# Local attention on TensorE: whole-tile scores with transposes, against scores of 32 queries x 48 keys and values in column groups

## Chip, cores and metric

One Trainium2 chip, all 8 cores, no exchange between them. The metric is the device time of the slowest core in microseconds, as the median of several runs. Core c holds tokens 1024 c to 1024 c + 1023 and a halo of 8 tokens on either side.

## What is computed

The input is 8192 tokens of 2048 values. Cut to what matters:

```python
x = x + layernorm(attention(layernorm(x)))       # 32 heads of 64, local window
x = x + layernorm(ffn(layernorm(x)))             # one 2048 x 2048 matmul with sign(weight), scaled

# attention, for each head
attn = einsum('bhnd,bhmd->bhnm', q, k) * 64 ** -0.5
m = local_mask(8, N)                             # keys j with i - 8 <= j < i + 8, weight (8 - |i-j|/2)/8
attn = softmax(where(m != 0.0, attn * m, -inf))
out = einsum('bhnm,bhmd->bhnd', attn, v) @ proj_w.T + proj_b
```

A query sees 16 keys. 32 neighbouring queries see 47 keys, so 48 hold them; 128 queries see 143, so 144 hold them.

## The kernel before

**Stages.** First x is loaded, normalised and transposed, and V is made for all heads (`v_tile`, and `v_halos` for the 16 tokens at the edges: four matmuls of 16 output partitions each, side by side in column groups). Then comes the attention stage. Last come the output projection (groups "p") and the feed-forward matmul (groups "f"), whose matmuls are all issued by `tail_mm` in the order of the list `order`; its first eight groups are `lead`.

**The attention stage** runs over 16 pairs of heads `ph`. A pair has 80 projection matmuls (`qk`) in five groups of 16: Q in two groups of 512 tokens, K in three of 347, 347 and 346. Each group ends in one of three PSUM banks; VectorE (`qk_copy`) copies Q and the first head's half of K, ScalarE (`k_copy`) the second half. The order is written out by hand for each engine, as a loop over G with lags. One old step g is 256 queries of a pair of heads (two query tiles i, two heads), so four steps make a pair and the stage has 64 of them, with 20 projection matmuls in each turn of the loop.

**One old step** goes through the engines so:
- TensorE: two `scores` matmuls, 128 queries x (2 heads x 144 keys).
- VectorE: `mask` multiplies by the window's weights out of PSUM; GpSimd: `bias` adds the window's minus infinity; VectorE: maximum.
- ScalarE: four exponents of 128 x 144 with their sums; VectorE: reciprocal of the sums; GpSimd: multiplies them in and writes bf16 (`pstrip`).
- TensorE: `transposes`, five of 128 columns into one PSUM bank; the fifth turns the last 16 keys of all four strips. ScalarE copies them to `ptbuf` and `ptail`.
- TensorE: `values`, two matmuls of 256 columns and one of 64 for the ends; VectorE and ScalarE each copy one head's half of the result to `attnT`.

**Around it.** GpSimd issues the loads of the weight strips of the next pair (`load_strip`, Q and K) between its own work. SyncE loads strips of the feed-forward weight, which ScalarE turns into signs (`sign`) and VectorE searches for its maximum (`amax`); 27 of the 32 lie inside the stage. At G == STEPS, GpSimd waits for the last projection group and then issues the load of the third and fourth quarter of the projection weight, whose place in SBUF is that of the transposed input until then:

```python
if G == STEPS:
    g_.wait_ge(group_mm, 5 * STEPS // 4)
    load_proj(2)
    load_proj(3)
```

`lead` uses the third quarter in its seventh group and the fourth in its eighth. While the last steps drain, TensorE does 56 matmuls of the first four groups (`early`); each engine works through its own instructions strictly in the order written. VectorE clears `KTz`, `pstrip` and `ptail` before the stage, between its copies of V.

## Time and profile before

| | |
|---|---|
| runs of the kernel before | 663.62, 664.39, 664.91 us, median 664.39 |
| span of the profiled execution, slowest core | 661.5 us (cores 658.1 to 661.5) |
| its own time | no separate time is given for it; its span is 2.9 us below the median of the runs |
| TensorE busy | 621.4 us, 94%, 3664 matmuls |
| VectorE, ScalarE, GpSimd busy | 412.8 us (62%), 340.2 us (51%), 244.2 us (37%) |
| mean granted TensorE clock of the slowest core | 0.992 |

The span goes from the first to the last instruction of a core. The chain of waits is the work that ended last, followed back from the last instruction, at each step to what released it. A matmul's time in a view is from its issue to its modelled end; matmuls overlap, so what TensorE spends on one is the distance between two starts. Times of VectorE and ScalarE are durations of single instructions, and a next independent instruction can start a little before one has ended. Lines as L631 are lines of the kernel: L631 projection of Q and K, L592 V, L608 halos of V, L647 scores, L655 and L656 transposes, L668 and L670 values, L700 tail matmuls, L569 transposes of the input.

### The profile page before, as it was taken

To read this page: it belongs to the slowest core of one execution; us is meant where nothing else is said; L and a number is where in the kernel's file an instruction comes from. 1 tells how busy PE (TensorE), PEld (TensorE's weight loads), DVE (VectorE), ACT (ScalarE), POOL (GpSimd) and SP (SyncE) were. 2 spreads that over 40 slices of the span, in tenths; PEclk is the share of its full clock that TensorE was granted. 3 is DMA by queue.
4 is the path that set the end of the run, shared out by engine and by line. 5 is a ranking of instruction groups with operands and counts; after the bars stand their busy time and mean duration, and the time that the engine had idled before them with its cause. 6 is when DMAs were issued, how large, how long until landed. Compare 5 with 4: busy or idle time off the path is not lost.

```text
span 661.5 us, 12799 instructions; the slowest of 8 cores (658.1 to 661.5 us)
## 1 busy us (share of the span) xinstructions
PE 621.4 (94%) x3664; PEld 330.6 (50%) x3664; DVE 412.8 (62%) x798; ACT 340.2 (51%) x1016; POOL 244.2 (37%) x394
## 2 busy tenths in 40 slices
PE   0799999999999999999999999899999999999990
PEld 0544444445666666666666666444444444444440
DVE  5975100203667777777777777532888884776766
ACT  3352000101778888888888888812544341424344
POOL 6112132122766777766676776700010010000000
PEclk9999999999999999999999999999999999999996
DMA  7999959920346666565566663795768869547465
GB/s 218 266 242 228 159 90 154 169 49 1 65 96 122 118 121 125 127 128 129 128 128 123 123 125 82 128 162 167 212 191 240 202 191 355 126 127 221 161 174 207
DMA packets 35028, 102.24 MB, mean 155 GB/s; under 512 B 18946, under 2 KB 18946, under 8 KB 28674
## 3 DMA queue, kind: packets, MB, share of 16 engines
q0 software_dynamic: 10944, 67.11, 45.2%
q1 hardware_dynamic: 24018, 34.31, 20.8%
q8 instruction: 33, 0.54, 0.3%
q14 instruction: 33, 0.27, 0.2%
HBM read 114.00 MB, written 16.78 MB: 198 GB/s over the span
## 4 chain that ended last, share of the span: by engine, by line
PE 81%; DMA 10%; DVE 3%; issue 2%; ACT 2%; POOL 0%; DVEq 0%; ACTq 0%; POOLq 0%
PE bank L631 33%; PE bank L700 26%; PE bank L592 14%; DMA xbuf<-x_shard 5%; DMA Wp<-proj_wt 5%; PE bank L647 2%; PE bank L655 2%; PE bank L668 2%; ACT junk L919 1%; DVE bnst L963 1%; ACT fbuf L925 1%; PE bank L608 1%; DVE fbuf L1103 1%; PE bank L656 0%; DVE fbuf L1204 0%
## 5 line engine op out<-in xcount | busy, mean ns | idle before, releaser
L631 PE MATMUL bank<-lnT,wbf 128*128 128x512 bf16 (+2 forms) x1280 | 248.4, 338 | 0.0
L631 PEld LDWEIGHTS bank<-lnT,wbf 128*128 128x128 bf16 x1280 | 122.8, 98 | 83.6
L893 ACT ACTIVATE tstrip<-tstrip,soft 128x144 f32<-128x144 f32 x256 | 103.0, 403 | 37.4 <-DVE soft L1083 36.5
L478 POOL TENSOR_TENSOR tstrip<-tstrip,maskb 128x288 f32<-128x288 f32 x128 | 93.3, 730 | 75.0 <-DVE tstrip L1006 74.8
L700 PE MATMUL bank<-Wp,attnT 128*128 128x512 bf16 x512 | 112.9, 379 | 1.5 <-DMA Wp<-proj_wt 1.0
L592 PE MATMUL bank<-vwbf,lnT 128*128 128x512 bf16 x512 | 112.9, 381 | 0.0
L700 PE MATMUL bank<-Wf,attnT 128*128 128x512 fp8e4 x512 | 110.7, 379 | 0.0
L1006 DVE TENSOR_TENSOR tstrip<-bank,maskm 128x288 f32<-128x288 f32 x128 | 58.1, 454 | 49.5 <-PE bank L647 48.0
L700 PEld LDWEIGHTS bank<-Wf,attnT 128*128 128x128 bf16 x512 | 50.1, 98 | 60.4
L700 PEld LDWEIGHTS bank<-Wp,attnT 128*128 128x128 bf16 x512 | 49.6, 98 | 60.5 <-issue 2.4
L592 PEld LDWEIGHTS bank<-vwbf,lnT 128*128 128x128 bf16 x512 | 49.9, 98 | 59.4 <-issue 1.4
L534 POOL TENSOR_TENSOR pstrip<-tstrip,soft 128x512 bf16<-128x512 f32 x64 | 66.6, 1041 | 0.0
L513 POOL COPY Vt<-VTOK 16x256 bf16<-16x256 bf16 x56 | 22.0, 392 | 95.4 <-ACT VTOK L807 50.7
L1000 DVE CAST VTOK<-bank 128x512 bf16<-128x512 f32 x16 | 10.9, 686 | 69.5 <-PE bank L592 69.5
L548 POOL DMA_DIRECT2D y_scratch<-abuf x8 | 4.4, 548 | 124.3 <-DVE abuf L1190 124.3
L807 ACT CAST VTOK<-bank 128x512 bf16<-128x512 f32 x16 | 9.4, 587 | 77.9 <-PE bank L592 77.9
L893 ACT ACTIVATION_READ_ACCUMULATOR tstrip<-tstrip,soft 128x1 f32 x256 | 47.8, 187 | 0.0
L1083 DVE TENSOR_REDUCE soft<-tstrip 128x4 f32<-128x576 f32 x64 | 47.4, 740 | 0.0
L880 ACT COPY ptbuf<-bank 128x512 bf16<-128x512 bf16 x64 | 37.5, 586 | 12.4 <-PE bank L656 11.2
L1022 DVE TENSOR_REDUCE amaxc<-fwstage 128x1 f32<-128x1024 f32 x32 | 38.5, 1209 | 5.2 <-DMA fwstage<-ffn_wt 5.2
L647 PE MATMUL bank<-KTz,QT 128*128 128x288 bf16 x128 | 36.6, 286 | 0.0
L822 ACT ACTIVATE Wf<-fwstage 128x1024 fp8e4<-128x1024 f32 x32 | 33.1, 1041 | 5.9 <-DMA fwstage<-ffn_wt 5.9
(109 smaller groups left out, 683.8 us busy)
## 6 DMA issues: line engine op xcount, KB each, us to landing
fwstage<-ffn_wt SPq DMA_DIRECT2D x32, 512.0 KB, 6.5
wbf<-qk_strips POOLq DMA_DIRECT2D x32, 512.0 KB, 6.7
xbuf<-x_shard POOLq DMA_DIRECT2D x8, 1024.0 KB, 17.6
Wp<-proj_wt POOLq DMA_DIRECT2D x4, 2048.0 KB, 33.7
xre<-x_shard POOLq DMA_DIRECT2D x8, 1024.0 KB, 8.1
y_scratch<-abuf POOLq DMA_DIRECT2D x8, 1024.0 KB, 5.0
ybuf<-y_scratch SPq DMA_DIRECT2D x8, 1024.0 KB, 8.3
out<-fbuf POOLq DMA_DIRECT2D x7, 1024.0 KB, 10.1
```

What stands on the lines that cost most here:

```text
L478: g_.tensor_add(ts3(g)[:, 2 * i:2 * i + 2, :], ts3(g)[:, 2 * i:2 * i + 2, :], window(maskb, g, i)).then_inc(biased, 1)
L534: g_.tensor_mul(pu(r_), ts3(r_)[:, :, 0:128], rtotal(r_)[:, :, None].broadcast_to([128, 4, 128])).then_inc(normed, 1)
L592: last = t.matmul(vbanks[n % 4][:], lnT[:, kc * TOK + 128 * vt:kc * TOK + 128 * vt + 128], vwbf[:, (ng % 2) * FULLW + kc * NB:(ng % 2) * F ...
L631: last = t.matmul(qkbanks[gg % 3][:, 0:wd], wslot(2 * ph + is_k)[:, kc * 128:(kc + 1) * 128], lnT[:, kc * TOK + c0:kc * TOK + c0 + wd], st ...
L647: t.matmul(sbanks[i][:, 0:QUERIES], qt(ph)[:, 128 * b:128 * b + 128], ktz(ph)[:, :, 128 * b:128 * b + KWIN], start=True, stop=True).then_i ...
L700: last = t.matmul(bank(i), attnT[:, kc * OWN + 128 * t_:kc * OWN + 128 * t_ + 128], rhs, start=(kc == 0), stop=(kc == 15))
L822: s.activation(fw_sign(i), fw_slot(i), AF.Sign, saturate=False).then_inc(signed, 1)
L880: s.copy(pt(h), tbank[:, 0:512])
L893: last = s.activation(ts3(m)[:, u, :], ts3(m)[:, u, :], AF.Exp, bias=neg_max(m)[:, u:u + 1], accum_out=total(m)[:, u:u + 1])
L1006: v.tensor_mul(ts3(g)[:, 2 * i:2 * i + 2, :], sbanks[i][:, 0:QUERIES].rearrange("p (h c) -> p h c", c=KWIN), window(maskm, g, i)).then_inc ...
L1022: v.reduce_max(amaxc[:, i:i + 1], fw_slot(i), axis=AX.X, apply_absolute_value=True).then_inc(amaxed, 1)
L1083: v.reduce_max(neg_max(m), ts3(m), axis=AX.X, negate=True).then_inc(maxed, 1)
```

## The change

The stage has 32 steps of 512 queries of a pair of heads, with 40 projection matmuls in each turn of the loop. Four blocks of 128 queries in a step are cut in four strips of 32. `scores` issues 16 matmuls, each 32 queries x (2 heads x 48 keys), whose results lie on 32 output partitions; four such in a row go to the four column groups. So the scores of a step are 128 x 384 (8 units of 48 keys) in one bank. Mask, bias, maximum and division are one instruction each a step, exponents eight of 128 x 48. TensorE's transposes and ScalarE's copies of them are gone; `turn_main` and `turn_rest` turn 32 x 32 blocks of the bf16 strips by VectorE from SBUF to SBUF, into buffers that stay zero outside the band. `values` issues 16 matmuls of 32 output partitions and 128 columns, and four of 64 columns for the ends; two PSUM banks take turns, and ScalarE alone copies the result. Q and K copies keep their split, with their places in the order written out anew. On GpSimd the division (`normalize`) now stands ahead of the loads. The host's mask arrays become narrower (48 columns a block). VectorE clears `pcomp` and `ptbuf` in place of `pstrip`.

```diff
-KWIN = 144
 KG = 347
-SW = NT * KWIN
-PSTEP = 5 * 128
+SUB = 32
+SKEY = SUB + 2 * HALO
+SW = NT * SKEY
...
-STEPS = 64
-LAG_S = 3
-LAG_T = LAG_S + 3
-QUERIES = 2 * KWIN
+STEPS = 32
+LAG_S = 1
+LAG_V = LAG_S + 2
+UNITS = 8
...
+    def o_out(g):
+        ph, half = divmod(g, 2)
+        return attnT[:, ph * OWN + 512 * half:ph * OWN + 512 * half + 512], obanks[g % 2][:]
...
+        return G - 5 if 0 <= G - 5 < ATT_STRIPS else None
...
+    DRAIN = (0, 6, 18, 30, 44, 56, 56)
...
+            def bias(g):
+                g_.wait_ge(masked, g + 1)
+                g_.tensor_add(ts4(g), ts4(g), window(maskb, g)).then_inc(biased, 1)
+
+            def normalize(g):
+                g_.wait_ge(recip, g + 1)
+                if g >= 2:
+                    g_.wait_ge(pt_made, g - 1)
+                g_.tensor_mul(pc(g)[:, :, 0:SKEY], ts3(g),
+                              rtotal(g)[:, :, None].broadcast_to([128, UNITS, SKEY])).then_inc(normed, 1)
...
+            for G in range(STEPS + LAG_V):
+                g, r_ = G - LAG_S, G - LAG_S - 1
+                if step(r_):
+                    normalize(r_)
+                if step(G) and G % 2 == 1 and 1 <= G // 2 < 15:
+                    load_strip(2 * (G // 2 + 1) + 1)
                 if G == STEPS:
-                    g_.wait_ge(group_mm, 5 * STEPS // 4)
+                    g_.wait_ge(group_mm, 5 * STEPS // 2)
                     load_proj(2)
                     load_proj(3)
                     g_.dma_start(out=xre[:], in_=x_hbm[HALO:HALO + 128, :]).then_inc(xre_in, 16)
                     g_.dma_start(out=lnw[:], in_=lnwb_bc[0]).then_inc(lnp_in[0], 16)
                     g_.dma_start(out=lnb[:], in_=lnwb_bc[1]).then_inc(lnp_in[1], 16)
-                if step(r_):
...
+            def scores(g):
+                ph, half = divmod(g, 2)
+                t.wait_ge(q_ev, g + 1)
+                t.wait_ge(k_evv, 3 * ph + 2 + half)
+                t.wait_ge(k_evs, 3 * ph + 2 + half)
+                if g >= 2:
+                    t.wait_ge(masked, g - 1)
...
+                for b4 in range(4):
+                    for j in range(4):
+                        c0 = 512 * half + 128 * b4 + SUB * j
+                        last = t.matmul(sbank(g)[SUB * j:SUB * j + SUB, b4, :, :], qt(ph)[:, c0:c0 + SUB],
+                                        ktz(ph)[:, :, c0:c0 + SKEY], start=True, stop=True)
+                last.then_inc(score_mm, 1)
...
+                ph, half = divmod(g, 2)
+                t.wait_ge(pt_made, g + 1)
...
+                out = obanks[g % 2][:].rearrange("p (b c) -> p b c", c=128)
+                for b4 in range(4):
+                    for c in range(4):
+                        t.matmul(out[SUB * c:SUB * c + SUB, b4, :],
+                                 VTOK4[:, ph, 4 * half + b4, SUB * c:SUB * c + SUB],
+                                 pt(g)[:, 2 * b4 + c // 2, :], start=(b4 == 0), stop=False)
+                for c in range(4):
+                    last = t.matmul(out[SUB * c:SUB * c + SUB, :, 112:128], Vt4[:, ph, half, SUB * c:SUB * c + SUB],
+                                    pt_ends(g)[:, c // 2, :, 16:32], start=False, stop=True)
...
+            for G in range(STEPS + LAG_V):
+                g, h = G - LAG_S, G - LAG_V
...
+                        qk(40 * G + 20 * part, 40 * G + 20 * part + 20)
...
+                        p = 2 * (G - STEPS) + part
+                        for i, kc in early[DRAIN[p]:DRAIN[p + 1]]:
...
-                if step(h):
-                    transposes(h)
                 between(0)
...
-                between(3)
+                    scores(g)
                 if step(h):
                     values(h)
+                between(1)
...
+            for G in range(STEPS + LAG_V):
+                m, o = G - LAG_S, G - LAG_V
+                if step(G) and G % 2 == 1:
+                    k_copy(5 * (G // 2) + 2)
                 if step(o):
                     s.wait_ge(o_mm, o + 1)
-                    dst, src = o_out(o, 1)
-                    s.copy(dst, src).then_inc(o_evs, 1)
-                for gg in done_groups(G - 1, 1):
-                    k_copy(gg)
+                    dst, src = o_out(o)
+                    s.copy(dst, src).then_inc(o_ev, 1)
+                if att_strip(G) is not None:
+                    sign(att_strip(G))
+                if step(G) and G % 2 == 0:
+                    k_copy(5 * (G // 2) + 1)
...
+                    for u in range(UNITS):
...
+                if step(G) and G % 2 == 1:
+                    k_copy(5 * (G // 2) + 4)
...
+            def mask(g):
+                if g >= 2:
+                    v.wait_ge(normed, g - 1)
+                v.wait_ge(score_mm, g + 1)
+                v.tensor_mul(ts4(g), sbank(g), window(maskm, g)).then_inc(masked, 1)
+
+            def turn_main(g):
+
+                v.wait_ge(normed, g + 1)
+                if g >= 2:
+                    v.wait_ge(o_mm, g - 1)
+                for j in range(4):
+                    rows = slice(SUB * j, SUB * j + SUB)
+                    v.transpose(pt(g)[rows, :, SUB * j:SUB * j + SUB], pc(g)[rows, :, 0:SUB])
+
+            def turn_rest(g):
+
+                for j in range(3):
+                    v.transpose(pt(g)[SUB * (j + 1):SUB * (j + 2), :, SUB * j:SUB * j + SUB],
+                                pc(g)[SUB * j:SUB * j + SUB, :, SUB:2 * SUB])
+                for b4 in range(4):
+                    last = v.transpose(pt_ends(g)[SUB * b4:SUB * b4 + SUB, :, b4, :],
+                                       pc(g)[96:128, 2 * b4:2 * b4 + 2, SUB:2 * SUB])
+                last.then_inc(pt_made, 1)
...
+            v.memset(pcomp[:], 0.0).then_inc(padded, 1)
+            v.memset(ptbuf[:], 0.0).then_inc(padded, 1)
             v.memset(ptail[:], 0.0).then_inc(padded, 1)
...
+            for G in range(STEPS + LAG_V):
+                g, r_ = G - LAG_S, G - LAG_S - 1
                 if step(r_):
                     v.wait_ge(exped, r_ + 1)
                     v.reciprocal(rtotal(r_), total(r_)).then_inc(recip, 1)
...
+                if step(G):
+                    qk_copy(5 * (G // 2) + 2 * (G % 2))
                 if step(g):
...
+                    mask(g)
+                if step(r_):
+                    turn_main(r_)
+                if step(G) and G % 2 == 1:
+                    qk_copy(5 * (G // 2) + 3)
                 if step(g):
-                    mask(g, 1)
+                    v.wait_ge(biased, g + 1)
+                    v.reduce_max(neg_max(g), ts3(g), axis=AX.X, negate=True).then_inc(maxed, 1)
+                if step(r_):
+                    turn_rest(r_)
+                if step(G):
+                    qk_copy(5 * (G // 2) + (4 if G % 2 else 1))
                 if att_strip(G) is not None:
                     amax(att_strip(G))
```

## Rows read from the trace of the kernel before

**Rows 1.** Busy us (count) of PE, PEld, DVE, ACT, POOL; clock, DMA share.
```profile
300.00:400.00 100.00, 100.00 (x709) 62.51 (x708) 75.41 (x161) 83.36 (x309) 70.72 (x107) 1.00 0.61 125
```

**Rows 2.** The chain of waits in order of time: start us, us, what.
```profile
176.33 1.08 PE bank L631 x5
...
381.21 1.08 PE bank L631 x5
...
416.10 32.63 DMA Wp<-proj_wt
449.08 169.39 PE bank L700 x784
```

**Rows 3.** Timeline over one old step: start us, us, engine, line, operation.
```profile
308.25 0.38 PE L668 MATMUL bank<-ptbuf,VTOK 128*128 128x256 bf16 x2
...
308.46 0.19 PE L670 MATMUL bank<-ptail,Vt 128*128 128x64 bf16 x1
...
308.49 0.39 PE L655 MATMUL bank<-identb,pstrip 128*128 128x128 bf16 x4
...
308.77 1.17 PE L631 MATMUL bank<-lnT,wbf 128*128 128x512 bf16 x5
...
309.78 0.29 PE L647 MATMUL bank<-KTz,QT 128*128 128x288 bf16 x1
...
309.91 1.63 PE L631 MATMUL bank<-lnT,wbf 128*128 128x346 bf16 x10
```

**Rows 4.** Timeline of TensorE around the halo matmuls, 16 output partitions each.
```profile
58.23 0.81 PE L592 MATMUL bank<-vwbf,lnT 128*128 128x512 bf16 x3
58.97 1.90 PE L608 MATMUL bank<-vwbf,lnT 128*16 128x512 bf16 x32
60.81 1.04 PE L592 MATMUL bank<-vwbf,lnT 128*128 128x512 bf16 x4
```

**Rows 5.** Groups of VectorE by form: busy us, mean ns, idle before.
```profile
L1083 DVE TENSOR_REDUCE soft<-tstrip 128x4 f32<-128x576 f32 x64 | 47.4, 740 | 0.0
L1022 DVE TENSOR_REDUCE amaxc<-fwstage 128x1 f32<-128x1024 f32 x32 | 38.5, 1209 | 5.2 <-DMA fwstage<-ffn_wt 5.2
...
L1072 DVE RECIPROCAL soft<-soft 128x4 f32<-128x4 f32 x64 | 11.1, 173 | 28.6 <-ACT tstrip L893 28.6
...
L1057 DVE COPY rolledb<-identb 128x112 bf16<-128x112 bf16 x1 | 0.2, 184 | 0.0
```

**Rows 6.** Timeline of VectorE, before the stage and in it.
```profile
67.99 0.69 DVE L1000 CAST VTOK<-bank 128x512 bf16<-128x512 f32 x1 [3.18 <-PE bank L592]
...
310.18 0.46 DVE L1006 TENSOR_TENSOR tstrip<-bank,maskm 128x288 f32<-128x288 f32 x1 [0.73 <-PE bank L647]
310.55 0.74 DVE L1083 TENSOR_REDUCE soft<-tstrip 128x4 f32<-128x576 f32 x1
```

**Rows 7.** Groups of ScalarE and GpSimd by form.
```profile
L893 ACT ACTIVATE tstrip<-tstrip,soft 128x144 f32<-128x144 f32 x256 | 103.0, 403 | 37.4 <-DVE soft L1083 36.5
...
L827 ACT ACTIVATE tst<-tst,epsv 128x1 f32<-128x1 f32 x15 | 4.4, 294 | 36.3 <-DVE tst L1111 36.3
...
L478 POOL TENSOR_TENSOR tstrip<-tstrip,maskb 128x288 f32<-128x288 f32 x128 | 93.3, 730 | 75.0 <-DVE tstrip L1006 74.8
```

**Rows 8.** The tile of the Q and K weight strips: loads' time.
```profile
DMA to landing us min/median/max: 6.1/6.7/22.6
```

**Rows 9.** Timeline at the end of the projection matmuls.
```profile
413.94 0.90 PE L631 MATMUL bank<-lnT,wbf 128*128 128x346 bf16 x5
...
415.51 1.12 POOL L474 DMA_DIRECT2D Wp<-proj_wt  x2
```

**Rows 10.** Busy time by stretch after TensorE's last matmul.
```profile
650.00:655.00 5.00, 0.00 (x0) 0.00 (x0) 4.15 (x13) 3.31 (x7) 0.53 (x1) 0.54 0.51 210
```

**Rows 11.** Timeline of TensorE after an early wait for its input.
```profile
22.03 1.86 PE L569 MATMUL bank<-identb,lnbf 128*128 128x128 bf16 x16 [2.57 <-DVE lnT L981]
...
25.40 1.22 PE L569 MATMUL bank<-identb,lnbf 128*128 128x128 bf16 x16
```

More of the change, by code:

```diff
@@ L289, in neg_max, with sbank @@
+    def sbank(g):
+        return sbanks[g % 2][:, 0:UNITS * SKEY].rearrange("p (b h c) -> p b h c", h=2, c=SKEY)
     def neg_max(g):
-        return soft[:, (g % 4) * 12:(g % 4) * 12 + 4]
+        return soft[:, (g % 2) * 24:(g % 2) * 24 + 8]
     def total(g):
-        return soft[:, (g % 4) * 12 + 4:(g % 4) * 12 + 8]
+        return soft[:, (g % 2) * 24 + 8:(g % 2) * 24 + 16]
     def rtotal(g):
-        return soft[:, (g % 4) * 12 + 8:(g % 4) * 12 + 12]
-    def done_groups(G, half):
-        return [n for n in range(5 * STEPS // 4) if step(G) and (16 * n + 15) // 10 == 2 * G + half]
@@ L650, in transposes @@
-            def transposes(g):
-                t.wait_ge(normed, g + 1)
-                if g:
-                    t.wait_ge(p_ev, g)
-                for u in range(4):
-                    t.transpose(tbank[:, u * 128:u * 128 + 128], pu(g)[:, u, :], ident[:])
-                last = t.transpose(tbank[:, 512:640], p_ends(g), rolled[:])
-                last.then_inc(p_tr, 1)
+            def scores(g):
[5 more added lines that the diff above has]
+                    t.wait_ge(masked, g - 1)
+                elif g == 0:
+                    t.wait_ge(*v_evacuated(31))
+                for b4 in range(4):
[4 more added lines that the diff above has]
+                last.then_inc(score_mm, 1)
@@ L1251, in _host_prep @@
     pcol = np.arange(128)[:, None]
-    jcol = np.arange(KWIN)[None, :]
+    rcol = pcol // SUB * SUB + np.arange(SKEY)[None, :]
     for c in range(NCORES):
```

196 lines of the change are left out of this document (48 added, 148 removed).

## The prediction

> **What bounds the kernel now.** I read the busy table by stretch first, to see which engine has no idle time in the stage that changes. From 300 to 400 us, all of it attention, TensorE is busy 100.00 of 100 us; VectorE is at 75, ScalarE at 83, GpSimd at 71 [rows 1]. So there an operation is worth its time on TensorE, and the others cost nothing until one of them becomes later than TensorE.
>
> Then the chain of waits, in order of time. It is TensorE without a break from the start of the stage to its end, in a pattern that repeats: the same piece stands at 176.33 and, twelve repeats later, at 381.21, so one pair of heads (four old steps) takes 204.88 / 12 = 17.07 us. After the stage the chain leaves TensorE: it goes through the load of the last quarters of the projection weights, 32.63 us from 416.10, and TensorE goes on at 449.08 without a break for 169 us [rows 2]. Whatever the stage gains must pass this load.
>
> The timeline of one step gives what attention costs TensorE. Two values matmuls start at 308.25, the strip of ends at 308.46, the transposes at 308.49, the next projection matmul at 308.77: 0.52 us. A score matmul starts at 309.78 and the next projection matmul at 309.91: 0.13, twice a step. A matmul of 64 columns holds the engine 0.03 us, one of 128 columns 0.28 / 5 = 0.056, so one of 96 about 0.042 [rows 3]. Four steps make 3.12 us, which leaves 13.95 for the 80 projection matmuls of a pair of heads.
>
> Until the last projection matmul there are score matmuls for 61 steps and the other block for 58: 61 x 0.26 + 58 x 0.52 = **46.0 us**. That is what the change can shorten.
>
> **The new work on TensorE.** The transposes go. A step now holds two old ones: 16 score matmuls of 96 columns, 16 values matmuls of 128, 4 of 64, each giving 32 output partitions. Laid end to end they are more than before; what decides is whether the four column groups run together. The halo matmuls do so in the kernel before: 32 of 512 columns start at 58.97 and the next full matmul at 60.81, so 1.84 us for 32, while four full ones take about 0.22 each [rows 4]. Four groups thus run at once, eight rounds of 0.22. The same rows price the change of shape: the third full matmul starts at 58.23 + 0.43 = 58.66 and would make room at 58.88, the first narrow one comes 0.09 later, and 1.84 is 0.11 over eight rounds; together 0.21 a block, in and out.
>
> By this a step costs 0.21 + 4 x 0.042 = 0.38 for scores and 4 x 0.056 + 0.027 = 0.25 for values, which follow in the same shape. Up to the last projection matmul there are 31 scores and 29 values: 11.8 + 7.3 = **19.1 us**, 26.9 less than before. Below this there is only the case that short blocks hide the change of shape (12.5 us). Above it: a round is here 0.04 to 0.06 us, and the rows only show that four weight loads hide behind a round of 0.22. The shortest pitch of load and matmul in these rows is 0.03 (the strip of ends, [rows 3]); at that pitch for every one of the 36, scores and values take 31 x 0.69 + 29 x 0.60 = 38.8. With no overlap it is 31 x (16 x 0.042 + 0.21) + 29 x (16 x 0.056 + 4 x 0.027) = 56.5. I take 19.1, since the halo matmuls are the only rows of this shape.
>
> The Trainium skill, "TensorEngine Tiling (Array Packing)", speaks against the choice: under "Instruction Overhead" each matmul carries some 60 cycles whatever its columns, and under "Feature Incompatibilities" column tiling goes without fast weight load. No row here has short rounds, so the trace neither bears it out nor refutes it; what it would give is the first rival's time, 20 us more than by the rows.
>
> **VectorE.** It loses two steps' half copies of the outputs and gets eleven turns a step: seven of 256 columns (32 partitions), four of 64. No row shows a turn. VectorE takes about 1.05 ns a column and 137 ns fixed (740 for 576, 1209 for 1024), and a copy in SBUF at least 184 for 112 [rows 5]; the next independent instruction starts 0.08 us before one ends (a mask of 0.46 us at 310.18, the next at 310.55, [rows 6]). At a column a cycle a turn of 256 takes 0.41 and holds the engine 0.33, one of 64 holds it 0.12; below, at the copy's fast rate, 0.15; above, if the block must be filled and emptied one after the other, 0.60. I take 0.34 and 0.14, that is 2.94 a step. The rest of two steps, each less its 0.08: masks of 384 columns 2 x 0.47, maxima 2 x 0.46, reciprocals 0.34, copies by the same rule 2 x 0.60 (512 columns) and 3 x 0.42 (347), strip maxima 2 x 1.13: 6.9. With the turns 12.8 us, against 2 x 0.63 + 13.95 = 15.2 on TensorE.
>
> **The chain of one step** decides whether the slack can be used. Count from the start of the scores in an even step. Scores end at 0.45; mask 0.55 to 1.1, GpSimd's bias (730 ns for 288 columns, so at most 0.97) to 2.2. VectorE has meanwhile done four turns (to 2.4); maximum to 2.9. ScalarE's eight exponents are now 48 columns wide: 403 ns at 144 and 294 for one column give 0.33 each [rows 7], so 3.0 to 5.8. VectorE does three long and four short turns, a copy and a strip maximum until 6.0; reciprocal to 6.15; copy of the K group to 6.6. TensorE's next scores need that copy at 0.63 + 20 x 0.147 + 8 x 0.147 + 12 x 0.22 = 7.4 (columns of 346 or 347 in proportion to 0.22 for 512). Slack 0.8 us. GpSimd divides from about 6.3 to 7.3 and only then issues the next K strip, which sits behind that wait in its queue; a strip lands 6.7 us after issue (median, 6.1 at least, [rows 8]), so at 14.0, and TensorE wants it at 14.7. Nothing stalls TensorE at my prices, but with little to spare. ScalarE loses the copies of the turned strips and has about 5 of 7.6 us to do; it is no bound. GpSimd's halved bias and end copies lie beside other work, and the longer clearing of buffers by VectorE (some 2 us more) lies before the stage, where its next copy waits 3.18 us for TensorE anyway [rows 6]; with that cover gone the copy and the values tile behind it would be 2 us late.
>
> **The handover at the end.** The weights can load only when the last projection matmul is through, at 413.94 + 0.73 = 414.67, and GpSimd issues at 415.51, 0.84 later [rows 9]. In the new order it first divides step 30: count from the scores of the last odd step; VectorE has one more copy (0.60), so the reciprocal ends at 6.75, the division at 7.9. The last projection matmul ends at 0.63 + 4 x 0.22 + 16 x 0.147 = 3.9. The load is issued 4.0 us late instead of 0.84: **3.1 us given back**. From the issue TensorE still waits 449.08 - 415.51 = 33.6 us. It has 112 matmuls (24 us) and the last steps for this time, with waits of its own, and reaches the last quarter at about 33 after those scores, while it lands at about 41.5: some 8 us idle, where before it was 0.95. The clock then falls: with TensorE idle the granted clock is 0.54 on average from 650 to 655 [rows 10], and after the 2.57 us wait at 22.03 the 16 transposes and 4 matmuls up to 25.40 run at half pace, sixteen in 1.86 us [rows 11], the 1.2 GHz level. Of those 3.4 us half is lost: **1.7 us**.
>
> **Sum.** -26.9 + 3.1 + 1.7 = -22.1 us on the profiled span of 661.5, so 639.4. The median of the runs, 664.39, lies 2.9 above that span; the same 2.9 gives **642 us**.
>
> **Rivals.** First, narrow matmuls have a floor of their own, because loads or issue don't hide behind rounds of 0.05 us. At 0.03 a matmul: -46.0 + 38.8 + 4.8 = -2.4, so 662. For it: every short matmul in the trace has a pitch of 0.03 or more. Against it: the halo loads hide four deep.
>
> Second, VectorE or the K strip becomes late. From a turn of about 0.45 us the K copy or the K strip reaches TensorE late, and each further 0.01 costs 7 turns x 16 = 1.1 us; at 0.50, 648 us; at 0.60 VectorE has 16.4 us a pair of heads against 15.2, so 19 us more: 661, little gain. For it: VectorE is at 75% already and no row shows a turn. The Trainium skill, "VectorE: DVE Perf Modes", section "The three transpose paths", gives 311 ns for 128 x 128; two of these a turn would be 0.62 and the sum, as an estimate, about 666.
>
> Third, on the other side: the column groups don't overlap at all in short rounds. Then 56.5 + 4.8 against 46.0 is 15 us slower, 680. The point is a pitch of (46.0 - 4.8 - 6.5) / 1076 matmuls = 0.032 us; above it the kernel is slower. Against it are the halo rows.
>
> **Numbers.** Forecast as worked out (634 to 650) 0.60; floor near 0.03 us (650 to 664) 0.17, 0.03 of it within 0.2%; VectorE or strip late 0.15, mostly 646 to 660, 0.03 of it without a gain; no overlap 0.08. No change means within 0.2%, 663.1 to 665.7, about what a measurement here can tell. The range 634 to 660 leaves out the third rival, the slow end of the first two, and little below. Faster 0.86, same 0.04, slower 0.10. The likeliest case has its own range of 634 to 650.
>
> **What would show it.** Right: a pair of heads repeats every 15.2 us; score matmuls of 32 partitions start in fours; TensorE is still near 100% busy in the stage; the chain still passes the weight load, with TensorE idle for several us before it and half pace after. Wrong: a pitch of score matmuls of 0.03 or more; gaps of TensorE ended by VectorE's K copy or a K strip; turns above 0.45 us; or a load that is issued soon after the last projection matmul.

## The result, and the profile after

The changed kernel takes 668.24 us (median of 4 runs, 667.90 to 668.54). Its ratio to the kernel before on the same chip, 664.0 us, is 1.0065, 95% interval 1.0052 to 1.0079: slower, by about 4 us, where 22 us less were forecast, and above the range. In a few executions of some kernels one die runs slower at a lower granted clock; the times here and below are medians of the others. The span of the profiled slowest core (core 5) is 666.4 us. Cores 1, 2, 5 and 7 span 663.6 to 666.4 us, the other four only 656.3 to 659.1, no more than before; the former end their projections later (415.2 to 417.6 us against 411.5 to 414.2). Lines of the changed kernel: L621 projections of Q and K, L640 scores, L654 and L658 values, L985, L990 and L993 turns, L1004 and L1006 copies of K and Q, L976 mask, L1069 maximum, L1058 reciprocal, L1010 strip maximum, L468 bias, L474 division, L460 and L464 loads of K strip and projection weights, L684 tail matmuls.

Busy time by stretch, changed kernel: us, then busy us (count) of PE, PEld, DVE, ACT, POOL, then clock, DMA share, GB/s.

```profile
150.00:190.00 40.00, 40.00 (x357) 22.49 (x355) 26.41 (x63) 16.96 (x76) 10.01 (x13) 1.00 0.27 43
...
250.00:380.00 130.00, 118.21 (x1179) 65.78 (x1178) 115.05 (x263) 73.46 (x294) 34.75 (x47) 1.00 0.59 123
```

From 150 to 190 us TensorE is busy all the time, as forecast, and the trace has the second and third pair of heads at 15.20 and 15.34 us (distance between their first projection matmuls). These steps come before the strip maxima of the feed-forward weight, which begin at G = 5. After that TensorE, which had no idle time here before [rows 1], is idle for 11.8 of 130 us, VectorE is busy for 115 of 130, and a pair from the sixth on takes 16.85 to 18.21 us, 17.2 on average (the fifth 19.69), no less than the 17.07 of before [rows 2].

Waits of TensorE in the changed kernel from 150 to 420 us: in total, times, longest.

```profile
PE bank L640 <- DVE KTz L1004: 12.1, 12, 1.4
PE bank L621 <- DMA wbf<-qk_strips: 8.4, 8, 2.5
```

The timeline of the changed kernel shows both kinds: the passage from an even turn of the loop to an odd one around 309 us, and the passage to the next even one in the last line. TensorE's weight loads are left out.

```profile
300.98 0.35 PE L640 MATMUL bank<-KTz,QT 128*32 128x96 bf16 x16
...
306.05 0.99 DVE L993 STREAM_TRANSPOSE ptail<-pcomp 32x64 bf16<-32x64 bf16 x4
...
307.08 0.51 DVE L1004 CAST KTz<-bank 64x347 bf16<-64x347 f32 x1
...
307.62 1.22 DVE L1010 TENSOR_REDUCE amaxc<-fwstage 128x1 f32<-128x1024 f32 x1
308.76 0.19 DVE L1058 RECIPROCAL soft<-soft 128x8 f32<-128x8 f32 x1
308.87 0.46 DVE L1004 CAST KTz<-bank 64x347 bf16<-64x347 f32 x1
...
309.17 0.82 POOL L474 TENSOR_TENSOR pcomp<-tstrip,soft 128x384 bf16<-128x384 f32 x1 [5.44 <-DVE soft L1058]
309.69 0.35 PE L640 MATMUL bank<-KTz,QT 128*32 128x96 bf16 x16 [1.19 <-DVE KTz L1004]
309.95 0.59 POOL L460 DMA_DIRECT2D wbf<-qk_strips  x1
309.98 0.41 PE L654 MATMUL bank<-ptbuf,VTOK 128*32 128x128 bf16 x16
310.16 0.56 DVE L976 TENSOR_TENSOR tstrip<-bank,maskm 128x384 f32<-128x384 f32 x1 [0.83 <-PE bank L640]
310.20 0.22 PE L658 MATMUL bank<-ptail,Vt 128*32 128x64 bf16 x4
310.35 6.84 PE L621 MATMUL bank<-lnT,wbf 128*128 128x512 bf16 x36
...
310.63 1.77 DVE L985 STREAM_TRANSPOSE ptbuf<-pcomp 32x256 bf16<-32x256 bf16 x4
...
312.42 0.69 DVE L1006 CAST QT<-bank 128x512 bf16<-128x512 f32 x1
313.14 0.55 DVE L1069 TENSOR_REDUCE soft<-tstrip 128x8 f32<-128x384 f32 x1
313.73 1.33 DVE L990 STREAM_TRANSPOSE ptbuf<-pcomp 32x256 bf16<-32x256 bf16 x3
...
317.98 0.75 PE L621 MATMUL bank<-lnT,wbf 128*128 128x347 bf16 x4 [0.80 <-DMA wbf<-qk_strips]
```

VectorE's second K copy stands behind the strip maximum and the reciprocal; the scores wait 1.19 us for it; then VectorE itself has nothing to do for 0.83 us, because its next instruction is the mask of these scores. GpSimd divides, and only then issues the K strip (309.95), for which TensorE waits 0.80 us at 317.98.

VectorE's groups of turns in the stage of the changed kernel (busy us, mean ns, idle before), to be held against [rows 5, 6]:

```profile
L985 DVE STREAM_TRANSPOSE ptbuf<-pcomp 32x256 bf16<-32x256 bf16 x120 | 52.1, 434 | 2.2 <-POOL pcomp L474 0.9
...
L993 DVE STREAM_TRANSPOSE ptail<-pcomp 32x64 bf16<-32x64 bf16 x120 | 28.6, 239 | 1.6
```

Four turns of 256 columns take 310.63 to 312.42, 0.447 us each, until the copy of Q begins: nothing of these turns lies beside the next instruction. A step's turns are 7 x 0.445 + 4 x 0.25 = 4.1 us.

The timeline at the end of the stage, changed kernel:

```profile
413.69 3.38 PE L621 MATMUL bank<-lnT,wbf 128*128 128x512 bf16 x20
...
421.12 0.19 DVE L1058 RECIPROCAL soft<-soft 128x8 f32<-128x8 f32 x1
...
421.51 0.83 POOL L474 TENSOR_TENSOR pcomp<-tstrip,soft 128x384 bf16<-128x384 f32 x1 [6.40 <-DVE soft L1058]
422.28 1.12 POOL L464 DMA_DIRECT2D Wp<-proj_wt  x2
...
454.34 6.00 PE L684 MATMUL bank<-Wp,attnT 128*128 128x512 bf16 x15 [5.74 <-DMA Wp<-proj_wt]
```

Busy time by stretch behind that wait (columns as above; the clock is the 0.50):

```profile
455.00:459.00 4.00, 4.00 (x11) 1.33 (x10) 0.00 (x0) 0.00 (x0) 0.00 (x0) 0.50 0.67 273
```

The last projection matmul ends at 413.69 + 3.38 = 417.07, the weights are issued 5.2 us later (415.51 after 414.84 before, [rows 9]), TensorE waits 5.74 us for them and then runs at 0.40 us a matmul, half pace: the granted clock, 1.00 up to 452 us, is 0.50 from 455 to 459, the 1.2 GHz level, and 1.00 again from 460.

### The profile page after: what moved, and what is told of

It reads as the page before. It is cut to its first block, busy times and chain, and to the rows that moved or that the text cites. A ratio compares the mean times of both kernels' runs of the same rounds, so it can differ in the third digit from the quotient of the medians.

```text
span 666.4 us, 12307 instructions; the slowest of 8 cores (656.3 to 666.4 us)
## 1 busy us (share of the span) xinstructions
PE 603.0 (90%) x4176; PEld 301.3 (45%) x4176; DVE 455.0 (68%) x921; ACT 267.7 (40%) x792; POOL 117.5 (18%) x174
## 4 chain that ended last, share of the span: by engine, by line
PE 46%; DMA 17%; DVE 17%; issue 12%; ACT 4%; POOL 2%; DVEq 1%; ACTq 0%; POOLq 0%
PE bank L684 22%; PE bank L582 14%; DMA wbf<-qk_strips 9%; PE bank L621 8%; DMA Wp<-proj_wt 5%; DVE ptbuf L985 4%; DMA vwbf<-v_w 4%; DVE ptbuf L990 3%; DVE ptail L993 2%; DVE soft L1069 2%; POOL pcomp L474 2%; ACT junk L891 2%; DVE KTz L1004 1%; ACT fbuf L897 1%; PE bank L640 1%
## 5 line engine op out<-in xcount | busy, mean ns | idle before, releaser
L621 PE MATMUL bank<-lnT,wbf 128*128 128x512 bf16 (+2 forms) x1280 | 231.8, 339 | 8.4 <-DMA wbf<-qk_strips 8.4
L621 PEld LDWEIGHTS bank<-lnT,wbf 128*128 128x128 bf16 x1280 | 122.3, 98 | 106.9 <-issue 13.2
L684 PE MATMUL bank<-Wp,attnT 128*128 128x512 bf16 x512 | 115.8, 389 | 6.3 <-DMA Wp<-proj_wt 5.7
L684 PE MATMUL bank<-Wf,attnT 128*128 128x512 fp8e4 x512 | 110.7, 379 | 0.0
L867 ACT ACTIVATE tstrip<-tstrip,soft 128x48 f32<-128x48 f32 x256 | 82.5, 323 | 41.9 <-DVE soft L1069 41.9
L684 PEld LDWEIGHTS bank<-Wp,attnT 128*128 128x128 bf16 x512 | 50.9, 100 | 69.7 <-issue 12.7
L684 PEld LDWEIGHTS bank<-Wf,attnT 128*128 128x128 bf16 x512 | 50.1, 98 | 60.4
L985 DVE STREAM_TRANSPOSE ptbuf<-pcomp 32x256 bf16<-32x256 bf16 x128 | 55.5, 434 | 4.3 <-POOL pcomp L474 2.9
L474 POOL TENSOR_TENSOR pcomp<-tstrip,soft 128x384 bf16<-128x384 f32 x32 | 26.4, 825 | 180.2 <-DVE soft L1058 180.2
L859 ACT CAST attnT<-bank 128x512 bf16<-128x512 f32 x32 | 18.8, 587 | 77.2 <-PE bank L658 77.2
L990 DVE STREAM_TRANSPOSE ptbuf<-pcomp 32x256 bf16<-32x256 bf16 x96 | 41.8, 436 | 1.9
L1010 DVE TENSOR_REDUCE amaxc<-fwstage 128x1 f32<-128x1024 f32 x32 | 38.8, 1219 | 3.5 <-DMA fwstage<-ffn_wt 2.7
L1080 DVE SCALAR_TENSOR_TENSOR abuf<-bank,projb 128x512 f32<-128x512 f32 x32 | 21.4, 687 | 21.0 <-PE bank L684 21.0
L508 POOL COPY Vt<-VTOK 16x512 bf16<-16x512 bf16 x28 | 16.9, 605 | 100.0 <-ACT VTOK L785 53.9
L468 POOL TENSOR_TENSOR tstrip<-tstrip,maskb 128x384 f32<-128x384 f32 x32 | 29.1, 910 | 29.4 <-DVE tstrip L976 28.7
L976 DVE TENSOR_TENSOR tstrip<-bank,maskm 128x384 f32<-128x384 f32 x32 | 17.7, 555 | 23.2 <-PE bank L640 23.1
```

The costliest lines, as they stand in the source:

```text
L468: g_.tensor_add(ts4(g), ts4(g), window(maskb, g)).then_inc(biased, 1)
L474: g_.tensor_mul(pc(g)[:, :, 0:SKEY], ts3(g), rtotal(g)[:, :, None].broadcast_to([128, UNITS, SKEY])).then_inc(normed, 1)
L621: last = t.matmul(qkbanks[gg % 3][:, 0:wd], wslot(2 * ph + is_k)[:, kc * 128:(kc + 1) * 128], lnT[:, kc * TOK + c0:kc * TOK + c0 + wd], st ...
L684: last = t.matmul(bank(i), attnT[:, kc * OWN + 128 * t_:kc * OWN + 128 * t_ + 128], rhs, start=(kc == 0), stop=(kc == 15))
L859: s.copy(dst, src).then_inc(o_ev, 1)
L867: last = s.activation(ts3(m)[:, u, :], ts3(m)[:, u, :], AF.Exp, bias=neg_max(m)[:, u:u + 1], accum_out=total(m)[:, u:u + 1])
```

## The experiments

My first theory was a ring: the scores of an odd step wait for the K copy, and VectorE waits for those scores. Its rival was that VectorE simply has too much to do. The second theory came after the K copy alone had been moved. All edits are to the changed kernel; the ratio is to the kernel before, where the changed kernel has 1.0065. Runs without a diff of their own combine edits that are shown. The changed kernel was not run again beside them; the kernel before was, on each chip, with 663.2 to 664.0 us, so times of different runs compare to about 1 us. "A pair" is the distance between the first projection matmuls of neighbouring pairs after the fifth, where no strip is waited for if there are such places. The last column leaves out single waits at the stage's last step; "K copy" is VectorE's. In the texts that were on record before the runs, theory A is the ring, theory B the late K strip, theory C the end of the stage, and e5 is the run with the three orders.

| run | us | ratio, 95% | a pair, us | TensorE's waits in the stage |
|---|---|---|---|---|
| maximum over 16 columns | 652.38 | 0.9823 (0.9791 to 0.9855) | 15.41 | strips |
| K strip first | 664.16 | 0.9997 (0.9976 to 1.0018) | 16.86 | K copy |
| weights first | 663.20 | 0.9985 (0.9961 to 1.0009) | 16.9 | K copy, strips |
| maximum in the gap | 650.34 | 0.9792 (0.9762 to 0.9822) | 16.10 | K copy, strips |
| these three orders | 646.91 | 0.9743 (0.9728 to 0.9757) | 16.10 | K copy |
| turn all partitions | 648.57 | 0.9774 (0.9748 to 0.9799) | 15.41 | strips |
| turn once, then copy | 655.04 | 0.9865 (0.9846 to 0.9885) | 15.6 | strips |
| turn once and three orders | 649.37 | 0.9778 (0.9764 to 0.9793) | 16.25 | K copy |
| K copy first | 670.71 | 1.0110 (1.0079 to 1.0140) | 15.7 to 19.4, all with strip waits | strips |
| K copy and loads first | 657.17 | 0.9906 (0.9889 to 0.9923) | 16.82 | ScalarE's and VectorE's K copies |
| the same, turn once | 639.44 | 0.9635 (0.9617 to 0.9652) | 15.41 | none |
| the same, values apart | 678.05 | 1.0231 (1.0198 to 1.0265) | 18.25 | ScalarE's K copy |
| reciprocal early alone | 661.66 | 0.9978 (0.9965 to 0.9992) | 16.58 | K copy |
| reciprocal and K copy early | 663.64 | 0.9996 (0.9971 to 1.0021) | 15.41; 15.7 to 17.2 on the slowest core | strips |
| reciprocal, K copy, loads early | 641.50 | 0.9689 (0.9650 to 0.9727) | 15.66 | none |

**Less work for VectorE.** First a shorter strip maximum, which leaves out most of each strip that lies in the stage:

```diff
+                src = fw_slot(i)[:, 0:16] if i < ATT_STRIPS else fw_slot(i)
-                v.reduce_max(amaxc[:, i:i + 1], fw_slot(i), axis=AX.X,
+                v.reduce_max(amaxc[:, i:i + 1], src, axis=AX.X,
```

> The changed kernel (668 us) with the maxima of the 27 weight strips in the stage taken over 16 columns instead of 1024, so that the scale is found from a part of the weight; all else as it was. VectorE then has 1.06 us less in every step in which a strip falls. Theory A, VectorE's ring (mask, turns, maximum, strip maximum, reciprocal, K copy, scores, mask) sets the pace: pairs of heads go from 16.9 back to the 15.2 to 15.4 us of the first pairs, 13 pairs times 1.5 to 2 us, so 643 to 650 us, and TensorE's waits for the K copy are gone. Theory B, the late K strip sets the pace: the strip is issued earlier too, so the time would fall alike, but waits for the strip would go first and waits for the K copy stay. Theory C, the loss is mostly at the end (late projection weights, half pace): no more than 5 us of gain.

Pairs of 15.41 us where no strip is waited for, and no wait for VectorE's K copy: with a microsecond less a step on VectorE, TensorE bounds those pairs again. The strip waits stay, and with them the time is 2 us above the 643 to 650 of theory A. Then the turns, seven in two instructions, whose values are others:

```diff
-                for j in range(4):
...
-                    v.transpose(pt(g)[rows, :, SUB * j:SUB * j + SUB], pc(g)[rows, :, 0:SUB])
+                v.transpose(pt(g)[:, :, 0:SUB], pc(g)[:, :, 0:SUB])
...
+                v.transpose(pt(g)[:, :, SUB:2 * SUB], pc(g)[:, :, SUB:2 * SUB])
```

> The changed kernel in which one turn of 128 partitions takes the place of the four of 32 partitions, and one that of the three behind it; the four short ones stay. The blocks land in the wrong columns, so this computes other values. Theory A with the cost of a turn set by its columns, not its partitions: each of the two takes 434 ns as one of 32 partitions did, VectorE has 2.2 us less a step, pairs fall to 15.2 to 15.5 us but for waits for the strip, 644 to 652 us. If a turn of 128 partitions costs four of 32: no change, 666 to 670.

Its pairs without strip waits are 15.41 us too. The group of the turns on VectorE in this run:

```profile
L983 DVE STREAM_TRANSPOSE ptbuf<-pcomp 128x256 bf16<-128x256 bf16 x32 | 13.9, 436 | 1.2 <-POOL pcomp L474 1.2
```

A turn of 128 partitions costs what one of 32 does. That suggests a version with the right values: one turn of the whole strip into a compact buffer, and copies to the places.

```diff
+                then(v.transpose(tc(g), pc(g)))
                 for j in range(4):
...
-                    v.transpose(pt(g)[rows, :, SUB * j:SUB * j + SUB], pc(g)[rows, :, 0:SUB])
+                    v.tensor_copy(pt(g)[rows, :, SUB * j:SUB * j + SUB], tc(g)[rows, :, 0:SUB])
```

The other two loops of turns are changed likewise.

> The changed kernel with all turns in one instruction of 128 partitions and 512 columns into a compact buffer, and eleven VectorE copies from there to the places that the turns wrote; the output is the reference's. Turn 0.71 us, a copy of 256 bf16 columns 0.14 to 0.33, one of 64 columns 0.1: about 2.2 us a step instead of 4.1. Theory A: pairs of 15.2 to 15.5 us but for strip waits, 644 to 652 us. If the copies in SBUF run at a column per 1.05 ns like the others, 0.71 + 7 x 0.33 + 4 x 0.13 = 3.5 us a step and about 656 us.

The groups of VectorE in this run:

```profile
L992 DVE COPY ptbuf<-tcomp 32x256 bf16<-32x256 bf16 x127 | 34.7, 274 | 4.6
...
L989 DVE STREAM_TRANSPOSE tcomp<-pcomp 128x512 bf16<-128x512 bf16 x32 | 22.5, 702 | 1.5 <-POOL pcomp L478 1.3 <-PE bank L662 0.2
```

Again the K copy is in time and only strips are waited for. At 655.04 us the run misses theory A's 644 to 652 and lies near the 656 of slow copies. So VectorE's load matters; these three do not yet say whether it is the work or its place.

**The order alone.** K strip ahead of the division on GpSimd:

```diff
-                if step(r_):
-                    normalize(r_)
                 if step(G) and G % 2 == 1 and 1 <= G // 2 < 15:
                     load_strip(2 * (G // 2 + 1) + 1)
+                if step(r_):
+                    normalize(r_)
```

> The changed kernel with the next K strip issued by GpSimd ahead of the division in odd steps. Theory A (VectorE's ring): cores that hardly wait for the strip keep pairs of 16.9 us; only the waits for the strip (3 to 8 us a core) fall away, and part of them comes back as waits for the K copy, so 660 to 667 us. Theory B (late K strip): pairs of 15.3 us and about 645 us.

The strip waits (8.4 us from 150 to 420 us in the changed kernel) are gone, but TensorE now waits 16.9 us for the K copy there instead of 12.1, and every pair takes 16.86 us, what pairs without a strip wait took before. Next the projection weights ahead of the last division:

```diff
+                if G == STEPS:
+                    g_.wait_ge(group_mm, 5 * STEPS // 2)
+                    load_proj(2)
+                    load_proj(3)
                 if step(r_):
                     normalize(r_)
...
                 if G == STEPS:
-                    g_.wait_ge(group_mm, 5 * STEPS // 2)
-                    load_proj(2)
-                    load_proj(3)
```

> The changed kernel with the load of the last two quarters of the projection weights issued by GpSimd ahead of the division of step 30, not behind it. Both A and B: the issue moves from about 4 to about 1 us behind the last projection matmul, TensorE's long wait ends 3 us earlier and the stage stays as it is, so 663 to 666 us. Theory C (the loss is at the end): 655 us or less.

The issue comes 0.54 us after the last projection matmul and the kernel is about 5 us shorter than the changed one (668.24 - 663.20; 3 to 8 by the two intervals), with pairs unchanged. Then the strip maximum from the end of a step to just ahead of the next mask, so behind the reciprocal and a copy:

```diff
                     qk_copy(5 * (G // 2) + 2 * (G % 2))
+                if att_strip(G) is not None:
+                    amax(att_strip(G))
                 if step(g):
...
-                if att_strip(G) is not None:
-                    amax(att_strip(G))
```

> The changed kernel with VectorE's strip maximum moved from the end of a step to just ahead of the mask, where VectorE waits 0.6 to 0.8 us for the scores. The same work in another order. Theory A: the K copy, which scores wait for, no longer stands behind the strip maximum; the ring shortens by up to 0.8 us in odd steps and the pairs go from 16.9 to about 15.7 us, 648 to 656 us. If it is the sum of VectorE's work alone that counts, whatever its order, the pairs stay at 16.9 and the time at 668. Theory B: 660 us or more, as the strip's issue hangs on the reciprocal, which moves by 1.1 us earlier in every step, so a part of the strip waits would go.

A pair is 16.10 us, not the 15.7 of theory A, and the K copy is still waited for at places; the time is 18 us below the changed kernel. All three orders in one kernel, and then with the single turn as well:

> The changed kernel with three changes of order together and the same work: strip maximum ahead of the mask, K strip ahead of the division, projection weights ahead of the division. From the runs so far: pairs of 16.1 us on all cores (ring with the maximum in the gap), no wait for a strip, weights issued under 1 us after the last projection matmul. Against 650.3 with the first of the three alone the slowest core loses its strip waits (about 3 us) and the late issue (3 us): 645 to 648 us. If the gains are not additive, because what the strip no longer waits for is waited for at the K copy: 649 to 651.

> The same with the three orders of e5 as well. Theory A and B together: nothing but TensorE sets the stage, all pairs 15.2 to 15.3 us, last projection matmul at about 388 us, TensorE goes on 34 us later at about 422, at half pace for some 3 us: 635 to 641 us, the time that the prediction gave less the late issue. If something else becomes late in the stage, pairs above 15.5 us would show it.

The first of these two has 646.91 us with the same instructions as the changed kernel. The second missed: less work, and 2.5 us slower. With the strip maximum ahead of the mask and the shorter turns, VectorE comes to the reciprocal before the exponents end; with it at the head of its queue it waits for ScalarE, and the K copy is queued behind (with the three orders alone such waits come to 1.8 us). VectorE's waits from 150 to 420 us in that run:

```profile
DVE soft L1066 <- ACT tstrip L872: 28.1, 32, 1.4
```

**The K copy by itself.** Moved to the end of the even step, ahead of the strip maximum:

```diff
-                if step(G):
-                    qk_copy(5 * (G // 2) + 2 * (G % 2))
+                if step(G) and G % 2 == 0:
+                    qk_copy(5 * (G // 2))
...
+                if step(G) and G % 2 == 0:
+                    qk_copy(5 * (G // 2) + 2)
                 if att_strip(G) is not None:
```

> One edit to the changed kernel: VectorE's copy of the second K group of a pair moves from the start of the odd step, where it stands behind the strip maximum and the reciprocal, to the end of the even step, ahead of the strip maximum. Ring theory (the scores of an odd step wait for this copy, and VectorE then waits for the scores): the copy is done about 1.2 us earlier, the scores do not wait, and a pair of heads takes 15.4 to 15.7 us in place of 16.9, but for waits for K strips, which are left as they were: 645 to 652 us. Rival, VectorE is simply full with the turns at 0.445 us: VectorE's work per pair does not change, the pairs stay at 16.8 or more, 664 to 669 us.

> The K copy ahead of the strip maximum, with GpSimd's loads (the K strip, and the projection weights at the end) ahead of its division. Ring theory: no waits for the K copy or for strips are left, 15.4 to 15.7 us a pair, and the weights are issued about 0.5 us after the last projection matmul: 637 to 643 us. If VectorE is simply full: 16.8 us a pair, about 660 us.

Here my first theory fell, and the figures of its rival came true (16.82 us a pair, 657.17 us). The waits for this copy were gone in the first of the two, yet it was no faster: it waits for strips instead. The second, without strip waits, repeats every 16.82 us on the cores. Its VectorE waits elsewhere (waits of VectorE from 250 to 380 us):

```profile
DVE ptbuf L986 <- POOL pcomp L474: 7.6, 15, 0.8
```

VectorE's turns wait for GpSimd's division, which waits for the reciprocal, which stands behind the strip maximum. A pair has 118.56 / 130 x 16.82 = 15.3 us of busy time for VectorE and 1.5 us of idle time: 1.0 is this wait, and 0.5 lies in gaps below 0.06 us between its instructions. With the turns the maximum is late, and with it ScalarE's exponents, behind which ScalarE's half of the K copy stands. TensorE waits for both halves (waits of TensorE in the same stretch):

```profile
PE bank L641 <- ACT KTz L795: 5.1, 8, 0.7
PE bank L641 <- DVE KTz L1005: 3.5, 8, 0.5
```

With the single turn on top there is room for the wait:

> As the run with the K copy and the loads first, and the eleven turns replaced by one turn of 128 x 512 (0.70 us) and eleven copies to the same places (0.22 to 0.27 and 0.18 us): VectorE has about 1 us a step less to do. If TensorE alone bounds the stage once the copy is early, a pair takes 15.2 to 15.4 us and the time is 635 to 641 us, 2 to 4 us below the run without the single turn. If the K copy is still what is late there, the gain is larger, 5 us or more.

Its busy time by stretch:

```profile
250.00:380.00 130.00, 130.00 (x1283) 73.46 (x1272) 116.26 (x313) 82.02 (x331) 37.94 (x50) 1.00 0.65 139
```

TensorE is busy for 130.00 of 130 us, and the run is 17.7 us below the one without the single turn, not 2 to 4: there the copies were still late. In the next run the values were taken away from the scores:

```diff
+                between(1)
                 if step(h):
                     values(h)
-                between(1)
```

> As the run with all three orders and the single turn, but the values matmuls of a step do not follow its scores directly: ten projection matmuls stand between them, so TensorE changes between full and 32-partition matmuls twice as often. If a change of shape costs 0.21 us in and out, as the halo matmuls gave, 31 steps cost 6 us more than that run. If short blocks hide the change of shape, no difference above 1 us.

Some 39 us slower than the run before, it missed both figures, and did not price the change of shape. It found one more ring: ScalarE's copy of the outputs, the head of its queue, waits 4.14 us for the later values, the exponents and the K copy come behind it, and TensorE waits 1.63 us for that. The timeline of that run:

```profile
310.74 0.59 ACT L864 CAST attnT<-bank 128x512 bf16<-128x512 f32 x1 [4.14 <-PE bank L663]
...
316.14 0.35 PE L645 MATMUL bank<-KTz,QT 128*32 128x96 bf16 x16 [1.63 <-ACT KTz L799]
```

**Work or waits.** The second theory: VectorE's work fits, but so closely that each wait the order forces on it becomes TensorE's. The test removes no work: the reciprocal goes to the end of its own step, so that the strip maximum lies beside the division.

```diff
-                if step(r_):
-                    v.wait_ge(exped, r_ + 1)
-                    v.reciprocal(rtotal(r_), total(r_)).then_inc(recip, 1)
...
+                if step(g):
+                    v.wait_ge(exped, g + 1)
+                    v.reciprocal(rtotal(g), total(g)).then_inc(recip, 1)
                 if att_strip(G) is not None:
```

> As the run with the K copy and the loads first, but VectorE takes the reciprocal of a step at the end of that step, ahead of the strip maximum, and not at the start of the next one. No work is removed: the strip maximum then lies beside GpSimd's division, for which VectorE waited 7.6 us of 130 in that run. New theory (VectorE has 15.3 us of work a pair, and the written order adds about 1.5 us of waits for the division or the scores): the waits are gone and a pair takes 15.4 to 15.6 us, 637 to 642 us. Rival (VectorE's instructions do not come closer together than in that run, whatever the order): 16.8 us a pair, about 657 us.

Its busy time by stretch:

```profile
250.00:380.00 130.00, 129.06 (x1265) 72.60 (x1263) 125.94 (x290) 79.83 (x317) 37.95 (x50) 1.00 0.66 137
```

VectorE is busy for 125.94 of 130 us, 15.2 us a pair, the waits list none for either engine there, and the time falls from 657.17 to 641.50 us with the same instructions. So it was waits that held these 15.7 us, not the work. But the first theory's rival keeps a small part: the other 4.06 us of VectorE lie in 223 gaps, none above 0.06 us. It is full, at 15.66 us a pair, 0.25 above the 15.41 at which TensorE bounds.

> The changed kernel with two moves on VectorE alone: reciprocal ahead of the strip maximum, K copy of the odd step ahead of both. GpSimd's order stays, so the weights at the end are issued late. New theory: a pair takes 15.4 to 15.7 us where no K strip is late; the strips are issued earlier too, because the division ahead of them no longer waits for the strip maximum, so few strip waits: 641 to 650 us. Rival: 16.8 us a pair or more, 660 to 670 us.

> The changed kernel with the reciprocal alone moved ahead of the strip maximum. The K copy of the odd step still stands behind the strip maximum, so the scores of that step wait for it and VectorE then waits about 0.8 us for the scores. New theory: one of two waits a pair is left, 15.3 + 0.8 = 16.1 us a pair, 648 to 658 us. Rival: no change from the changed kernel, 16.9 us a pair, 664 to 669 us.

Both missed their times (663.64 and 661.66 us). Alone, the early reciprocal leaves the K copy late: 16.58 us instead of 16.1, so the wait for the scores costs more than its own 0.8 us. With the K copy early too, pairs without a strip wait take 15.41, but the strip is issued only at 307.35, behind the division, and is 0.74 us late at 315.11. The timeline of that run:

```profile
307.35 0.59 POOL L460 DMA_DIRECT2D wbf<-qk_strips  x1
...
315.11 0.75 PE L621 MATMUL bank<-lnT,wbf 128*128 128x347 bf16 x4 [0.74 <-DMA wbf<-qk_strips]
```

So three things each hold a pair near 16.3 to 16.9 us: the K copy, the division, the strip. Against the changed kernel's 668.24 us, mending one of them alone gives 664 (strip), 671 (K copy) or 662 (division); K copy and division together 664, K copy and loads 657; all three, with the weights' load, 641.5. The maximum in the gap, 650, is one move, but it takes the strip maximum from in front of the reciprocal (and so of the division and the strip's issue) and of the K copy at once.

## Why the prediction was wrong, by its steps

On the slowest core the span was forecast as 639.4 us and is 666.4. The stage loses more than these 27 us: the last projection matmul ends at 417.07 us, where 414.84 - 26.9 = 387.9 was forecast, 29 us late.

**New work on TensorE: right.** Scores 309.69 to 309.98, values and ends to 310.35: 0.66 us a step against 0.63. A score matmul has a pitch of 0.29 / 16 = 0.018 us, so the first and third rivals (0.03 and no overlap) did not come. The rule that spoke against it, "TensorEngine Tiling (Array Packing)" of the Trainium skill, section "Instruction Overhead", put 60 cycles on each matmul; the trace does not bear it out for these short rounds, and the measurement decides. As an estimate from that figure, 60 cycles at 2.4 GHz are 0.025 us. A pair where TensorE alone bounds takes 15.41 us against 15.2.

**VectorE: the failed step.** The duration of a turn, 0.41 us, was nearly right (0.434), but how long it holds the engine ("I take 0.34 and 0.14") was not: the turns follow each other at 0.445 and 0.25 us. That is 7 x 0.105 + 4 x 0.11 = 1.2 us a step, 2.4 a pair: 15.2 in place of 12.8, against 15.2 on TensorE. By the walk through one step, the K copy is then ready at 7.8 and not at 6.6 us, behind the 7.4 at which it is needed: the seven long turns use up 0.74 of the 0.8 us of slack, and the four short ones add 0.44. In the trace the scores of the even step start at 300.98; the copy ends at 309.33, after 8.35 us, and TensorE wants it after 7.52.

The term came from [rows 6], where the next instruction starts 0.08 us before the mask ends. Both instructions there have 128 partitions. VectorE's timeline in the run with turns of all partitions:

```profile
310.98 0.55 DVE L1065 TENSOR_REDUCE soft<-tstrip 128x8 f32<-128x384 f32 x1 [0.81 <-POOL tstrip L468]
311.45 0.43 DVE L987 STREAM_TRANSPOSE ptbuf<-pcomp 128x256 bf16<-128x256 bf16 x1
```

This turn starts 0.08 us before the maximum ends, so a turn as such does not forbid the overlap. In the changed kernel the turn behind the same maximum, which writes from partition 32 on, starts 0.04 us after its end (313.14 + 0.55, 313.73), while the first turn of the step, which reads and writes from partition 0 on, starts 0.09 before the mask ends (310.16 + 0.56, 310.63). The copies of 32 partitions in the run with the single turn follow each other without overlap too, 0.23 us apart at 0.22 each. So in these traces the overlap is lost where an instruction starts at other partitions than the ones before it; no run tested this by itself. The maximum behind the copy of Q loses its 0.08 us as well (312.42 + 0.69, 313.14); the turn before that copy reads from partition 96 on. So VectorE needs somewhat more than these 15.2: 15.66 us a pair in the run in which it never waits.

**The second rival: right in kind, wrong in price.** VectorE's K copy and the K strip became late, as it said, but it counted a late turn once, 1.1 us for each 0.01, and gave 648 us for a turn of 0.50. It left out that the late engine then waits itself, for the scores or the division, because its next instruction depends on the one that it delayed; so VectorE, which gets by with 15.66 us a pair without such waits, took 16.8 us or more. This is the step that cost the forecast its sign. The runs show it by removing the waits and no work (657.17 to 641.50 us).

The page that was weighed there, "VectorE: DVE Perf Modes" of the Trainium skill, section "The three transpose paths", gives 311 ns for 128 x 128. The runs agree for one such turn as an estimate (434 ns less 128 columns at (702 - 434) / 256 ns is 300), but a turn of 256 columns is not two of them.

**GpSimd's order: right that it matters, wrong that it would be in time.** The strip was forecast at 14.0 with 0.7 us to spare; its issue hangs on the division and so on the reciprocal, which the turns had delayed. In the trace it is issued 9.0 us after the even step's scores, not 7.3, takes 8.0 us, not 6.7, and lands at 17.0, where TensorE wants it at 16.2.

**The handover: right, somewhat low.** 3.1 us given back was the forecast; the issue came 5.2 us after the last projection matmul and no longer 0.7, so 4.5. TensorE waits 5.74 us where some 8 were forecast, and the half pace costs 15 x (0.40 - 0.22) = 2.7 us, not 1.7. From the end of the last projection matmul to TensorE's last matmul it is 236.9 us on the slowest core and was 231.3: 5.6 us more, where 4.8 were forecast. The run with the weights first takes back about 5; TensorE still waits 3.80 us for them there.

**What stays open.** In kernels with strip waits the fifth pair takes up to 21 us on some cores, with a strip load of up to 22 us; its cause was not looked for. The change of shape on TensorE has not been measured by itself, nor the change of starting partition on VectorE, and the single turn together with the early reciprocal was not run.

## What to carry to other kernels

When two engines each need nearly the whole period, don't compare their sums alone: follow in each queue what the next instruction waits for, since a wait there comes back to the same engine a step later. An edit that mends one of several such rings can show next to nothing (6.6 us faster to 2.5 slower here); judge it with the others mended. Price a new instruction by the distance to the next one, not by its duration: where the slack is 0.8 us, 0.1 us on each of eleven decides. A maximum or another instruction that nobody waits for belongs where its engine would otherwise wait for another's answer; here that was worth 16 us without a change of work.

## What the hardware showed that I had not expected

- A turn by VectorE goes by its columns, whatever the partitions: 434 ns for 32 x 256 and 436 for 128 x 256, 239 for 64 columns, 702 for 512, about 1.05 ns a column and 170 ns fixed.
- In these traces VectorE starts an instruction some 0.08 us before the one in front ends (maximum to turn of 128 partitions, 311.45 against 311.53), but 0.01 to 0.04 after it where the starting partition changes (turn to turn, 0.447 us apart at 0.434; maximum to turn, 313.73 against 313.69).
- One turn of 128 x 512 and eleven copies (274, 219 and 175 ns) are cheaper for VectorE than eleven turns: 0.70 + 4 x 0.27 + 3 x 0.22 + 4 x 0.175 = 3.1 us a step against 7 x 0.435 + 4 x 0.239 = 4.0, by durations.
- Matmuls of 32 output partitions run four at a time even in rounds of 96 columns: 16 in 0.29 us, at most 0.07 a round with the change of shape in it.
